# A four-layer graph network: edge counts moved ahead of the node load, zeros issued from the same block, records scattered from an earlier group

### What does this kernel compute?

```python
h = jnp.maximum(_layernorm(x, axis=-1), 0.0)
x = x + _L0_gnn_ref(h, ...)      # two graph convolutions: 256 -> 128 -> 256
h = jnp.maximum(_layernorm(x, axis=-1), 0.0)
x = x + _L1_gnn_ref(h, ...)      # messages per edge, softmax weights over edges by destination
h = jnp.maximum(_layernorm(x, axis=-1), 0.0)
x = x + _L2_gnn_ref(h, ...)      # three attention layers
h = jnp.maximum(_layernorm(x, axis=-1), 0.0)
x = x + _L3_gnn_ref(h, ...)      # one attention layer with self loops
```

### Which lines change?

`load_nodes` and `zero_table` are no longer stages of their own. `adjacency` is the first stage. Its DVE stream begins with the zeros and with the padding of x; its ACT stream begins with the eight zero transfers, followed by the loads of x and w1; its POOL stream begins with the identity. PE waits for the identity before it turns the keys, and DVE waits for the node loads at the end of the stage. n0 and p0 come behind `adjacency`, and take 12 and 16 records to scatter. `PLAIN_TURNS` goes from 3 to 2, so that two records stand behind each group from group 8 on.

```diff
         @block.gpsimd
         def _(pool):
+            pool.memset(ident[:], 0.0).then_inc(ident_set, 1)
+            pool.wait_ge(ident_set, 1)
+            pool.affine_select(out=ident[:], in_=ident[:], compare_op=ALU.not_equal, fill=1.0, base=0,
+                               pattern=[[-1, P]], channel_multiplier=1).then_inc(ident_set, 1)
             pool.sem_inc(cells_free, SLOTS)
...
             pe.wait_ge(keys_ready, 1)
+            pe.wait_ge(ident_set, 2)
...
         @block.scalar
         def _(act):
+            act.wait_ge(zeros_set, 1)
+            for q in range(ZD):
+                act.dma_start(table.rearrange("(q p w) -> q p w", q=ZD, p=P)[q], zeros[:, 0:ZW]).then_inc(table_zero, 16)
+            full = (NB - 1) * P
+            act.dma_start(x[:, 0:NB - 1, :], rows_of(x_in[0:full, :])).then_inc(nodes_loaded, 16)
+            act.wait_ge(x_padded, 1)
+            act.dma_start(x[0:N - full, NB - 1, :], x_in[full:N, :]).then_inc(nodes_loaded, 16)
+            act.dma_start(w1[:], w1_in.rearrange("(k p) n -> p k n", p=P)).then_inc(nodes_loaded, 16)
             act.sem_inc(values_ready, SLOTS)
...
         @block.vector
         def _(dve):
+            dve.memset(zeros[:].bitcast(U32), 0).then_inc(zeros_set, 1)
+            dve.memset(x[:, NB - 1, :], 0.0).then_inc(x_padded, 1)
             dve.memset(empty[:], 0.0).then_inc(empty_set, 1)
...
             dve.wait_ge(dinv_ready, 1)
-
-
-PLAIN_TURNS = 3
+            dve.wait_ge(nodes_loaded, 48)
+
+
+PLAIN_TURNS = 2
...
-                load_nodes(nc, x, a["x"], w1, a["L0_gnn_W1"], ident)
-                zero_table(nc, zeros, cells, table_zero)
-                normalise(nc, "n0", x, h)
-                project(nc, "p0", h, 2, None, 128, f1, ident, None, w1)
-                adjacency(nc, a["src"], a["dst"], a["edge_attr_2"], cells, table_zero, zeros, h, key_rows, ident, dinv, records)
+                nodes_loaded = nc.alloc_semaphore("nodes_loaded")
+                adjacency(nc, a["src"], a["dst"], a["edge_attr_2"], cells, table_zero, zeros, h, key_rows, ident, dinv, records,
+                          (x, a["x"], w1, a["L0_gnn_W1"]), nodes_loaded)
+                normalise(nc, "n0", x, h, records)
+                project(nc, "p0", h, 2, None, 128, f1, ident, None, w1, records=records)
```

More of the change, by code:

```diff
@@ L132, in scatter_records @@
     records.next = min(records.next + n, T)
[L135 to L162, removed]
 NG = 5
@@ L350, in _, with adjacency @@
             dve.wait_ge(taken, NB * (2 if attention else 1))
[L353 to L371, removed]
+def adjacency(nc, src, dst, attr, table, table_zero, zeros, room, key_rows, ident, dinv, records, nodes, nodes_loaded):
     with ExitStack() as ctx:
@@ L434, in adjacency @@
                                "beyond_ready", "beyond_summed", "ranked"))
+        zeros_set, x_padded, ident_set = s.sem("zeros_set"), s.sem("x_padded"), s.sem("ident_set")
+        x, x_in, w1, w1_in = nodes
         (edges_in, keys_ready, keys_turned, keys_copied, keys_out, consts_set, pair_set, same_ready, same_used, own_ready,
```

### What does the profiler show before the change?

The page is one execution under the profiler, slowest core; times in us unless marked ns, Lnnn a source line. Parts: engine busy times, 40 slices in busy tenths (PEclk is TensorE's granted clock), DMA queues, the critical chain, the costliest instruction groups (busy, mean ns, idle before and its releaser), DMA issues. The chain is left out here.

```text
span 4587.8 us, 75546 instructions
## 1 busy us (share of the span) xinstructions
PE 2683.6 (58%) x26874; PEld 2338.9 (51%) x26874; DVE 3300.8 (72%) x5736; ACT 2458.8 (54%) x4684; POOL 1498.3 (33%) x1226
## 2 busy tenths in 40 slices
PE   2223222058600566564399974889847888639997
PEld 2112111034400334333399874878837888538887
DVE  4999666043300677776799987889977889779997
ACT  3223222000200544442699975878948889669997
POOL 0777788866667777770000000000000000100000
PEclk8555555579855666666799997999978999879999
DMA  6223232266100222220121211121102121012111
GB/s 265 33 33 49 33 33 9 0 159 163 45 17 18 51 50 50 49 46 5 39 71 43 57 33 37 44 71 36 55 5 75 42 64 56 10 39 66 47 56 58
DMA packets 330204, 242.67 MB, mean 53 GB/s; under 512 B 86728, under 2 KB 318410, under 8 KB 328906
## 3 DMA queue, kind: packets, MB, share of 16 engines
q1 hardware_dynamic: 246474, 188.80, 14.0%
q0 software_dynamic: 82304, 29.95, 6.8%
q10 hardware_dynamic: 1152, 20.58, 1.1%
HBM read 211.56 MB, written 27.68 MB: 52 GB/s over the span
## 5 line engine op out<-in xcount | busy, mean ns | idle before, releaser
L484 POOL DMA_INDIRECT table<-adj_value,adj_cell x392 | 620.8, 1584 | 198.7 <-issue 190.0
L1462 PE MATMUL g1a_ps<-g_parts,g1a_pos 128*128 128x195 bf16 x2500 | 440.0, 251 | 123.5 <-DVE g1a_side L1574 115.7
L1462 PE MATMUL g2a_ps<-g_parts,g2a_pos 128*128 128x195 bf16 x2500 | 436.8, 250 | 120.9 <-DVE g2a_side L1574 99.8
L985 POOL DMA_INDIRECT l_row<-node_rows,l_rec x416 | 460.4, 1107 | 132.8 <-issue 126.1
L1462 PE MATMUL g3a_ps<-g_parts,g3a_pos 128*128 128x195 bf16 x2500 | 431.4, 248 | 107.5 <-DVE g3a_side L1574 106.5
L1462 PE MATMUL g0a_ps<-g_parts,g0a_pos 128*128 128x195 bf16 x2500 | 430.4, 248 | 105.8 <-DVE g0a_side L1574 104.9
L704 DVE TENSOR_SCALAR_CACHE_REDUCE adj_same<-adj_rows,adj_key 128x1792 bf16<-128x1792 f32 (+1 forms) x392 | 448.7, 1209 | 30.3 <-issue 13.7
L999 PE MATMUL l_ps<-l_value,l_hot 128*128 128x260 f32 x832 | 345.4, 577 | 181.8 <-issue 92.9
L1489 ACT ACTIVATE g1a_side<-g1a_er,g_elb 128x512 f16<-128x512 f32 (+1 forms) x700 | 407.8, 663 | 76.0 <-PE g1a_ps L1464 71.8
L539 PE MATMUL adj_ps<-adj_pair,adj_same 128*128 128x2 bf16 x2940 | 133.7, 165 | 532.8 <-DVE adj_same L704 530.1
L1489 ACT ACTIVATE g2a_side<-g2a_er,g_elb 128x512 f16<-128x512 f32 (+1 forms) x700 | 407.8, 664 | 69.9 <-PE g2a_ps L1464 65.7
(11 more groups left out here) (380 smaller groups left out, 6413.4 us busy)
## 6 DMA issues: line engine op xcount, KB each, us to landing
gcn_cols<-table SPq DMA_DIRECT2D x24, 1600.0 KB, 8.2
adj_rows<-key_rows SPq DMA_DIRECT2D x28, 896.0 KB, 4.4
table<-zeros ACTq DMA_DIRECT2D x8, 2512.5 KB, 27.3
g0a_cols<-table SPq DMA_DIRECT2D x8, 1024.0 KB, 5.5
g1a_cols<-table SPq DMA_DIRECT2D x8, 1024.0 KB, 5.4
g2a_cols<-table SPq DMA_DIRECT2D x8, 1024.0 KB, 6.1
g3a_cols<-table SPq DMA_DIRECT2D x8, 1024.0 KB, 5.4
l_row<-node_rows,l_rec POOLq DMA_INDIRECT x416, 2.6
```

Of the source, the lines that this page charges most:

```text
L484: pool.indirect_dma_start(out=table.rearrange("(w o) -> w o", o=1), out_offset=bass.IndirectOffsetOnAxis(cell[:, u, k:k + 1], 0), in_=valu ...
L985: pool.indirect_dma_start(out=row[:, u, k, :], out_offset=None, in_=node_rows, in_offset=bass.IndirectOffsetOnAxis(rec[:, j, 0:1].bitcast( ...
L1462: pe.matmul(bank[:, 0:HW], pos[:, slot, b - b0, j * P:(j + 1) * P], parts[:, b, 0, k, :], start=(b == 0), stop=False, skip_group_check=True)
```

### How fast was the old version?

| | us |
|---|---|
| median of 3 runs | 4582.62 (4581.59 to 4592.7) |
| the profiled execution | 4589.54 |
| its span, first to last instruction | 4587.8 |
| start to the first instruction of `adjacency` | 66.55 |
| first scatter into the table | 106.13 |
| start of the split behind the edge counts | 936.00 |
| first gather of the edge layer | 1468.65 |

### What did the forecast say?

No engine fills the kernel: stages in sequence, each with its own limit, GpSimd bounding the edge counts. Terms -17.2 - 2 + 37.2 + 2 - 46.7 = -26.7 us gave a median of 4556 us, range 4531 to 4575.

### What happened to the run time?

The kernel now needs 0.78% less time.

The changed kernel took 4541.09 us (median of 5 runs, 4538.15 to 4547.7), the kernel before 4581.59 on the same chip: ratio **0.9922** (95% interval 0.9904 to 0.9939). Run again later on another chip without any edit, it took 4545.02 against 4575.64: 0.9933 (0.9912 to 0.9955). So the change gains 31 us in the one study and 40 in the other. 4556 was forecast.

What follows compares the result with a forecast made beforehand.

Steps and rivals of the forecast that it cites:

- The start: Two removed stages and the first block up to GpSimd's first scatter: a gain of 17.2 us (12.4 to 21.9).
- Y: GpSimd's first scatter in the edge counts, 106.13 us before the change, forecast at 89.
- So I let the key rows wait for the zeros: At the start: SP's key rows move only once the zeros have drained at 55.2 us, giving X = 69.
- X: The first comparison of the edge counts, 86.28 us before the change, forecast at 69 (64.4 to 73.9).
- a fixed first-use delay: GpSimd's 10.65 us of idleness before the identity's select, taken as fixed; key rows issued at about 17.4 us.
- Rival 1: At the start, zeros yield to SP's small transfers a turn at a time: X = 64.4, sum -31, 4551 us; chance 12%.
- ScalarE may stand at its issues ... so that is covered: At the start, ScalarE may be held behind the full queue, without cost because its first product is due at X + 18.
- Records from group 8: In the edge counts, four groups go from 29.5 to 28.7 us: -2 us (0 to -3.2), eight records free.
- n0 and p0: Behind the edge counts: +37.2 us on the path, and +2 (0 to +4) for p0's 16 records and PE's cold clock.
- The tail: At the edge layer, 36 records placed earlier leave 104 instead of 140 to scatter before the first gather: -46.7 us.
- the case's own range: The main forecast's sum of -34 to -19 us, from X between 64.4 and 73.9 and 3 us for other terms: 4548 to 4564.
- Rivals 2 to 5: Fair shares at the start (4535 us, 13%), late constants (4566, 11%), p0 at low clock (4572, 6%), slower start (4602, 5%).

Runs made afterwards that it cites:

- rows_first: The changed kernel with the first four loads of key rows issued on SP ahead of the four transfers that clear the records; 4539.29 us (one run).
- rows_nodes: The changed kernel with key-row reads ahead of the clears, node and weight loads on SP behind them, ScalarE's first increments early; 4534.4 us (one run).

### Why was the prediction right, and where it wasn't?

The direction and the range were right (4541 within 4531 to 4575); the size was 15 us short against the first median; in the profiles 3 of them lie on the path that the sum described and 12 behind it.

- **The start: mechanism wrong, size small.** 17.2 was forecast for Y (12.4 to 21.9), 22.7 measured. The step that failed is "So I let the key rows wait for the zeros", read from one overlap at the zeros' end. That overlap was too short to tell: 3.9 us without a packet of SP's are no longer than the start of the key rows in the changed kernel, some 4 us, after which they went on beside the zeros. X came at 63.62, just below the lower bound of 64.4, but by another way, packets in turn; that the two lie so close is luck. The key rows also left at 14.23 instead of 17.4, because the identity's select began at 8.98 after 7.97 us of idleness; "a fixed first-use delay" was wrong (the select began between 8.20 and 9.97 in the runs with the new order, at 11.60 and 11.66 with the old), and what sets it stays open. Rival 1 had the number (64.4) and the kind of service; its turn was a whole zero transfer, and the measured turn is one packet of 20 KB. The Trainium skill (DMA: Bandwidth & Descriptors, Queues, rings and completion order) has turns of a packet of 9 to 17 descriptors; the trace agrees on turns by packets, with 64 against 56, and what one of its packets is in descriptors it doesn't show. The prediction's estimate from that page, seven turns of 6 us from 17.4, adds up to 59 and not to 64.
- **"ScalarE may stand at its issues ... so that is covered": wrong.** The issue stood until 72.05 and PE waited behind it until 74.42. It cost nothing only because the other chain ended at the same time; rows_first and rows_nodes show both. The prediction named ScalarE's products, and not its increment that PE waits for behind the same queue.
- **Records from group 8: right.** 1.3 us between Y and the end, forecast 2; no pause at group 8.
- **n0 and p0: right in the main, wrong in the detail.** 41.5 us against 39.2, within the 43 allowed. The 2 us for the cold clock were not needed: the clock was 1.00. In their place p0 is bound by its 16 records, 4.1 us.
- **The tail: right.** 104 records in 133.2 us (135 forecast), 47.2 from the split to the gather (46.7).
- **The sum to the first gather:** -29.7 against -26.7, within the case's own range of -34 to -19. What was left out lies behind it: the sum took every later stage at the length of the one profile of before, where the third attention layer had all three reloads of PE's code (40 packets, 631.4 us). That layer varies by up to 18 us between these kernels, and by 7 between two profiles of the same code (620.8 and 613.6), which may be why one study gives 40 us and the other 31. The kernel before has one profile only, so how often it pays for all three reloads is not known; what lies behind the gather is not counted as the change's gain. So that the median fell as far as 4541 is probably in part luck.
- Rivals 2 to 5: no fair shares in bytes (X at 64, not 36), no late constants, no low clock in p0, no slower start.

### What carries over to other kernels?

Work moved out from under a transfer onto the path is lost time until something else is put beside it: here the new order costs 14 us alone, and pays only with the records that another engine does in its shadow. Before an issue is put ahead of an engine's first work, ask what stands behind it if the issue is held, the increments included; and since large packets hold up small ones of another queue one for one, put the small transfers on whose landing a chain waits ahead, or make the large ones' packets smaller. When a stage that no edit touches changes its length between builds, count the packets of the instruction queue in it before explaining it by clocks or contention.

### What did the runs show of the hardware?

- Two DMA queues with work were served about packet for packet, whatever their size: 64 to 56, 62 to 62, 163 to 164 packets in 3 us, with 20 KB against 0.5 KB a piece in the first.
- One issue of 53 KB, behind the zeros and the node load on the same queue, held its engine for 55.97 us.
- The first packet of a transfer issued beside the zeros came some 4 us after the issue (key rows: 14.23 to 18; in the kernel before, edge loads: 66.55 to 70.4); without them, the key rows' first packets came within 1 us.
- A loop on PE can reload its code at each jump back: nine packets of 16.5 KB and some 6 to 11 us each time, up to three times per layer. 150 useless products far ahead of the loop took 1.2% off the time against the kernel before, where the changed kernel had 0.7%: 19 us less than the changed kernel. It removed the reloads in two layers and put them into another (607.5 instead of 587.8).
- TensorE's granted clock stayed at 1.00 from the start to 910 us, 836 of them light work (166.8 us busy), while no dense stretch had come before; with 150 products ahead of the same work it was 0.50 (64 to 900 us), and so it was in the kernel before, behind p0.
